# Routed two-layer experts: first layer computed turned, with W1 streamed per tile, and 23 tiles for 24

### What does this kernel compute?

```python
def _L2_ffn_ref(x, Wr, br, W1, b1, W2, b2):
    D_MODEL, D_FF, N_EXP = (256, 1024, 8)
    xf = x.reshape(-1, D)                                   # 2048 x 256
    logits = xf @ Wr.T + br
    expert_idx = jnp.argmax(logits, axis=-1)
    h = jax.nn.relu(jnp.einsum('td,efd->etf', xf, W1) + b1[:, None, :])
    y = jnp.einsum('etf,edf->etd', h, W2) + b2[:, None, :]
    out = y[expert_idx, jnp.arange(xf.shape[0])]
```

### Which lines change?

W1 becomes the stationary operand and the turned tokens stream past it: 16 matmuls of 128 columns give the hidden layer already turned, in two PSUM banks per buffer, from which ScalarE rectifies directly. The transposes of the hidden rows and VectorE's copy go away. W1 is no longer held whole in SBUF: SyncE reads each tile's expert number and loads that expert's W1 (1 MB) into one of two buffers, once the tile before the last is through its first layer. W2 stays in SBUF. The number of tiles is 23, the most that 2048 tokens of eight experts can fill. Regions of the arena are laid out anew (left out here: the views of later stages that move with them).

```diff
-NT2 = T + E2
+NT2 = T + E2 - 1
...
-        W1 = arena[:, 0:E2 * C * F2].rearrange("p (e n) -> p e n", e=E2)
-        W2 = arena[:, E2 * C * F2:].rearrange("p (e n) -> p e n", e=E2)
+        W1 = arena[:, 8192:8192 + 2 * C * F2].rearrange("p (u n) -> p u n", u=2)
+        W2 = arena[:, 16384:].rearrange("p (e n) -> p e n", e=E2)
...
+        def hidden_bank(u, half):
+
+            return bank[2 + 2 * u + half]
+
         def expert_tiles_sync(sp):
...
+            def load_weight(i, u):
+                e = sp.value_load(route[5]["expert"][0:1, bass.ds(i, 1)], min_val=0, max_val=E2 - 1)
+                sp.dma_start(W1[:, u].rearrange("p (c n) -> p c n", c=C), weight(d["W1"][bass.ds(e * D, D), :])).then_inc(w1_tile[u], 16)
+
+            sp.wait_ge(*expert_ready.at(5, 1))
+            load_weight(0, 0)
+            load_weight(1, 1)
             sp.wait_ge(*scattered.at(5, T * 16))
             load(0, 0)
             load(1, 1)
...
                 load(q + 2, u)
+                sp.wait_ge(*hidden_done.at(5, 2 * q + 2))
+                load_weight(q + 2, u)
...
-            def hidden(i, u, e):
+            def hidden(i, u, turn):
+
                 pe.wait_ge(*inT_ready.at(5, i + 1))
-                for h in range(2):
+                pe.wait_ge(w1_tile[u], 16 * turn + 16)
+                for k in range(8):
                     for c in range(C):
-                        ins = pe.matmul(bank[2 + h], xinT[:, u, c * P:(c + 1) * P],
-                                        W1[:, e, c * F2 + h * 512:c * F2 + h * 512 + 512] if isinstance(e, int) else
-                                        arena[:, bass.ds(e * (C * F2) + (c * F2 + h * 512), 512)],
-                                        start=(c == 0), stop=(c == C - 1))
-                ins.then_inc(hidden_done.sem, 1)
-
-            def turn_hidden(i, u):
-                pe.wait_ge(hpre_copied, i + 1)
-                for k in range(8):
-                    ins = pe.transpose(bank[4 + k // 4][:, k % 4 * P:(k % 4 + 1) * P], hpre[:, u, k * P:(k + 1) * P], ident[:])
+                        ins = pe.matmul(hidden_bank(u, k // 4)[:, k % 4 * P:(k % 4 + 1) * P],
+                                        W1[:, u, c * F2 + k * P:c * F2 + (k + 1) * P],
+                                        xinT[:, u, c * P:(c + 1) * P], start=(c == 0), stop=(c == C - 1))
                     if k % 4 == 3:
-                        ins.then_inc(hidden_turned.sem, 1)
+                        ins.then_inc(hidden_done.sem, 1)
 
             def output(i, u, e):
                 pe.wait_ge(h_act, (i + 1) * 2)
+                if not isinstance(i, int) or i >= 2:
+                    pe.wait_ge(*out_ready.at(5, i - 1))
...
-            pe.wait_ge(expert5_loaded, 2 * E2 * 16)
+            pe.wait_ge(expert5_loaded, E2 * 16)
             def step(i, u, turn):
 
-                now, ahead = expert_of(i), expert_of(i + 1)
-                hidden(i + 1, 1 - u, ahead)
+                hidden(i + 1, 1 - u, turn - 1 + u)
                 turn_in(u, turn)
-                output(i, u, now)
-                turn_hidden(i + 1, 1 - u)
+                output(i, u, expert_of(i))
...
-            hidden(NT2 - 1, 1, expert_of(NT2 - 1))
-            output(NT2 - 2, 0, expert_of(NT2 - 2))
-            turn_hidden(NT2 - 1, 1)
-            output(NT2 - 1, 1, expert_of(NT2 - 1))
+            hidden(NT2 - 1, 0, NT2 // 2)
+            output(NT2 - 2, 1, expert_of(NT2 - 2))
+            output(NT2 - 1, 0, expert_of(NT2 - 1))
...
-                        act.wait_ge(*hidden_turned.at(5, 2 * i + k // 4 + 1))
-                    ins = act.activation(hact[:, u, k * P:(k + 1) * P], bank[4 + k // 4][:, k % 4 * P:(k % 4 + 1) * P],
+                        act.wait_ge(*hidden_done.at(5, 2 * i + k // 4 + 1))
+                    ins = act.activation(hact[:, u, k * P:(k + 1) * P], hidden_bank(u, k // 4)[:, k % 4 * P:(k % 4 + 1) * P],
                                          ACT.Relu, bias=b1col[:, bass.ds(e * 8 + k, 1)])
...
-            def copy_hidden(i, u):
-                dve.wait_ge(*hidden_done.at(5, i + 1))
-                dve.tensor_copy(hpre[:, u], psum[:, 2:4].rearrange("p b n -> p (b n)")).then_inc(hpre_copied, 1)
...
                 for e in range(E2):
-                    sp.dma_start(W1[:, e].rearrange("p (c n) -> p c n", c=C), weight(d["W1"][e * D:(e + 1) * D])).then_inc(expert5_loaded, 16)
                     sp.dma_start(W2[:, e].rearrange("p (k n) -> p k n", n=D), weight(d["W2"][e * F2:(e + 1) * F2])).then_inc(expert5_loaded, 16)
                 expert_tiles_sync(sp)
```

More of the change, by code:

```diff
@@ L243, in build @@
         br5 = side[:, 4184:4184 + E2]
-        hpre = xn[:].rearrange("p g t d -> p (g t d)")[:, 0:2048].rearrange("p (u n) -> p u n", u=2)
         hact = xn[:].rearrange("p g t d -> p (g t d)")[:, 2048:4096].rearrange("p (u n) -> p u n", u=2)
         gathered5 = side[:, 0:T * D].rearrange("p (k d) -> p k d", d=D)
-        used[0] = 24576
+        used[0] = 0
         w6 = carve(3 * C * D).rearrange("p (w c n) -> p w c n", w=3, c=C)
@@ L262, in build @@
         col6 = carve(2 * 4 * GT).rearrange("p (u k t) -> p u k t", u=2, k=4)
-        GU = arena[:, 0:E4 * C * 2 * F4].rearrange("p (e c n) -> p e c n", e=E4, c=C)
-        DOWN0 = E4 * C * 2 * F4
+        GU0, DOWN0, TAIL = 16384, 8192, 0
+        GU = arena[:, GU0:GU0 + E4 * C * 2 * F4].rearrange("p (e c n) -> p e c n", e=E4, c=C)
         DW = arena[:, DOWN0:DOWN0 + E4 * D].rearrange("p (e n) -> p e n", e=E4)
-        TAIL = DOWN0 + E4 * D
         sgate = side[:, 0:C * FS].rearrange("p (c n) -> p c n", c=C)
@@ L276, in build @@
             region.rearrange("p (c n) -> p c n", c=C)
-            for region in (arena[:, TAIL - 2048:TAIL - 1024], arena[:, TAIL - 1024:TAIL], side[:, 3200:4224])]
-        hshared = arena[:, 30184:30184 + 2048].rearrange("p (h n) -> p h n", n=GN)
+            for region in (arena[:, GU0 - 2048:GU0 - 1024], arena[:, GU0 - 1024:GU0], side[:, 3200:4224])]
+        hshared = arena[:, 5608:5608 + 2048].rearrange("p (h n) -> p h n", n=GN)
         xn_flat = xn[:].rearrange("p g t d -> p (g t d)")
@@ L282, in build @@
         qout = xnT[:].rearrange("p u c n -> p (u c n)").rearrange("p (u n) -> p u n", u=2)
[L283 to L286, removed]
+        qtanh = arena[:, 4096:5120].rearrange("p (u t n) -> p u t n", u=2, t=4)
+        qhid = arena[:, 5120:6144].rearrange("p (u t n) -> p u t n", u=2, t=4)
+        qhidT = arena[:, 6144:7168].rearrange("p (u n) -> p u n", u=2)
+        gathered7 = arena[:, GU0:GU0 + T * K4 * D].rearrange("p (t k d) -> p t k d", t=T, k=K4)
         before = sb("before", [P, P], BF16)
@@ L322, in build @@
                 tiles_b=part(P // 2, BF16),
-                passed=part(NT_ // 2, BF16),
+                passed=part((NT_ + 1) // 2, BF16),
                 expert=part(NT_, I32) if s_ == 7 else sb(f"expert{s_}", [1, NT_], I32)[:],
@@ L481, in build @@
         expert5_loaded = sem("expert5_loaded")
+        w1_tile = [sem(f"w1_tile{u}") for u in range(2)]
         logits_done, logits_read, hot_ready = (series(k, {s: G for s in (5, 7)}) for k in ("logits_done", "logits_read", "hot_ready"))
@@ L488, in build @@
         scattered = series("scattered", {5: 16 * T, 7: 16 * T * 4})
-        in_loaded = [series(f"in_loaded{u}", {5: 8 * NT2, 7: 32 * NQ}) for u in range(2)]
+        in_loaded = [series(f"in_loaded{u}", {5: 16 * ((NT2 + 1 - u) // 2), 7: 32 * NQ}) for u in range(2)]
         rowid_made = sem("rowid_made")
@@ L495, in build @@
         in_turned, inT_ready = (series(k, {5: NT2, 7: 2 * NQ}) for k in ("in_turned", "inT_ready"))
-        hidden_done, out_done, out_ready = (series(k, {5: NT2, 7: NQ}) for k in ("hidden_done", "out_done", "out_ready"))
-        hidden_turned = series("hidden_turned", {5: 2 * NT2, 7: NQ})
-        hpre_copied, h_act = sem("hpre_copied"), sem("h_act")
+        hidden_done = series("hidden_done", {5: 2 * NT2, 7: NQ})
+        out_done, out_ready = (series(k, {5: NT2, 7: NQ}) for k in ("out_done", "out_ready"))
+        hidden_turned = series("hidden_turned", {7: NQ})
+        h_act = sem("h_act")
         extras5_ready, rowid5_made = (sem(k) for k in ("extras5_ready", "rowid5_made"))
@@ L507, in build @@
         wr7_loaded = sem("wr7_loaded")
-        sent = [series(f"sent{u}", {5: 16 * NT2 // 2, 7: 16 * 4 * NQ // 2}) for u in range(2)]
+        sent = [series(f"sent{u}", {5: 16 * ((NT2 + 1 - u) // 2), 7: 16 * 4 * NQ // 2}) for u in range(2)]
         w6_loaded, max_found, max_turned, max_diag, max_spread, w6_rounded, kp_done, kp_ready, ctx6_done, ctx6_ready = (
@@ L775, in route_tensor @@
             pe.wait_ge(*passed_ready.at(s, 1))
-            pe.matmul(bank[7][0:1, 0:r["NT"]], ones_bf[0:E, 0:1], r["passed"][0:E], start=True,
+            pe.matmul(bank[7][0:1, 0:r["NT"]], ones_bf[0:E, 0:1], r["passed"][0:E, 0:r["NT"]], start=True,
                       stop=True).then_inc(expert_done.sem, 1)
@@ L832, in route_vector @@
             ch.settle()
```

(79 more changed lines are left out.)

### What did one profiled run look like?

The page is one execution under the profiler, slowest core; times in us unless marked ns, Lnnn a source line. Parts: engine busy times, 40 slices in busy tenths (PEclk is TensorE's granted clock), DMA queues, the critical chain, the costliest instruction groups (busy, mean ns, idle before and its releaser), DMA issues.

```text
span 1545.4 us, 18867 instructions
## 1 busy us (share of the span) xinstructions
PE 1297.7 (84%) x6050; PEld 760.5 (49%) x6051; DVE 771.4 (50%) x2122; ACT 437.5 (28%) x842; POOL 290.6 (19%) x310
## 2 busy tenths in 40 slices
PE   5999999999348799899998639999768889799993
PEld 3534334334234344444443526667545555688862
DVE  7373573563964255556652502222266563255546
ACT  2212212212052244435434103333132211233320
POOL 2100100100121000000000031111011555155550
PEclk9999999999677699999998569999875689899997
DMA  9999992000100000000100851110106622355536
GB/s 314 338 337 330 330 334 87 0 0 0 30 25 1 1 1 1 0 1 1 31 1 1 309 196 34 34 34 29 64 31 208 204 83 89 98 160 158 157 120 263
DMA packets 136659, 171.35 MB, mean 111 GB/s; under 512 B 8464, under 2 KB 124944, under 8 KB 136464
## 3 DMA queue, kind: packets, MB, share of 16 engines
q1 hardware_dynamic: 126992, 143.81, 30.2%
q0 software_dynamic: 9600, 26.65, 4.8%
HBM read 68.11 MB, written 102.32 MB: 110 GB/s over the span
## 4 chain that ended last, share of the span: by engine, by line
PE 69%; DVE 16%; ACT 4%; DMA 3%; issue 3%; POOL 3%; SPq 2%; DVEq 0%; ACTq 0%; POOLq 0%
PE psum L1873 11%; PE psum L1212 5%; PE psum L1196 5%; PE psum L2046 5%; PE psum L1000 5%; PE psum L2102 3%; PE psum L1864 2%; PE psum L1017 2%; DVE arena L2626 2%; DVE arena L2448 2%; PE psum L2079 2%; PE psum L2032 2%; PE psum L2126 2%; PE psum L1901 2%; POOL xs L870 2%
## 5 line engine op out<-in xcount | busy, mean ns | idle before, releaser
L1873 PE MATMUL psum<-arena 128*128 128x512 f32 x432 | 206.4, 617 | 0.0
L2626 DVE TENSOR_REDUCE arena<-psum 128x4 f32<-128x616 f32 x128 | 102.1, 798 | 126.9 <-PE psum L2046 125.6
L2046 PE MATMUL psum<-arena 32*128 32x308 f32 x512 | 112.0, 516 | 24.2 <-DVE arena L2626 22.9
L1873 PEld LDWEIGHTS psum<-arena 128*128 128x128 f32 x432 | 79.0, 195 | 97.8 <-issue 97.8
L1140 POOL DMA_INDIRECT ys<-xnT,arena x96 | 92.1, 960 | 104.6 <-DVE xnT L1106 82.1
L2220 ACT ACTIVATE arena<-psum,arena 128x512 f32<-128x512 f32 x72 | 49.1, 686 | 192.0 <-PE psum L1873 180.1
L2334 ACT ACTIVATE arena<-psum 128x2048 f32<-128x2048 f32 x40 | 75.0, 1874 | 76.9 <-PE psum L2083 59.9
L1000 PE MATMUL psum<-arena,xn 128*128 x384 | 90.7, 390 | 1.4 <-ACT xn L1051 0.9
L1212 PE MATMUL psum<-arena,xn 128*128 x384 | 88.6, 385 | 2.0 <-ACT xn L1258 2.0
L1196 PE MATMUL psum<-arena,side 128*128 x192 | 88.1, 602 | 1.0 <-ACT side L1251 0.6
L2046 PEld LDWEIGHTS psum<-arena 32*128 32x128 f32 x512 | 41.9, 200 | 92.1 <-DVE arena L2626 61.4
(11 more groups left out here) (397 smaller groups left out, 2245.8 us busy)
## 6 DMA issues: line engine op xcount, KB each, us to landing
xs<-zeros SPq DMA_DIRECT2D x8, 8576.0 KB, 59.5
arena<-in_W SPq DMA_DIRECT2D x16, 1024.0 KB, 14.0
xn<-xs SPq DMA_DIRECT2D x96, 134.0 KB, 2.3
arena<-in_gate_up SPq DMA_DIRECT2D x4, 2048.0 KB, 15.7
arena<-ys SPq DMA_DIRECT2D x4, 2048.0 KB, 15.3
arena<-in_down SPq DMA_DIRECT2D x4, 1024.0 KB, 15.4
xs<-zeros SPq DMA_DIRECT2D x1, 3120.0 KB, 16.4
side<-xs SPq DMA_DIRECT2D x24, 130.0 KB, 2.2
```

The costliest lines, as they stand in the source:

```text
L1873: ins = pe.matmul(bank[dict(hn=4, r=5, z=6, xn=7)[k]][:], lhs[:, cols], r, start=(start and n == 0), stop=(stop and n == len(w) - 1))
L2046: ins = pe.matmul(bank[4 + i][:, 0:2 * M].rearrange("p (h m) -> p h m", h=2), qhT[rows, n % 3, c, t * P:(t + 1) * P], keys[rows, l, c, b, ...
L2626: dve.tensor_reduce(neg[:, n % 2, t, 2 * pair:2 * pair + 2, 2 * c:2 * c + 2], psum[:, 4:6, 0:2 * M].rearrange("p b (h m) -> p b h m", h=2) ...
```

### How long did it take before?

| | |
|---|---|
| time, median of 3 runs | 1556.6 us (1555.96 to 1561.25) |
| profiled execution | 1547.12 us, span 1545.4 us |
| granted TensorE clock over the span | 0.888 of full |
| TensorE busy | 1297.7 us, 84% of the span |
| share of TensorE in the chain of work that ended last | 69% |
| first layer's matmuls (L1196) | 88.1 us, 192 instructions |
| second layer's matmuls (L1212) | 88.6 us, 384 instructions |
| transposes of the hidden rows (L1205) | 24.9 us, 192 instructions |
| VectorE's copy of the hidden rows (L1277) | 29.4 us, 24 instructions |
| the stretch 912 to 1100 us | TensorE busy 186.37 of 188.00 us, granted clock 0.99, DMA share 0.11 |

### What happened to the run time?

The kernel now needs 1.6% less time.

The kernel after the change takes 1535.25 us (median of 4, 1531.43 to 1537.4) against 1556.28 us (median of 4, 1555.66 to 1561.25) for the kernel before in the same comparison: ratio 0.9835, 95% interval 0.9801 to 0.9868. A second comparison on another occasion gave 1530.11 against 1558.29 us, ratio 0.9843 (0.9765 to 0.992). So the gain is about 1.6%, 21 and 28 us by the medians.

A forecast was written before the change was run, and what follows sets the result against it. The prediction took TensorE to set the pace of the routed experts. Savings of 13 us in the periods, 8 for the tile and 5 at the end, less about 1 at the first tile, gave -25 us: 1531 us, range 1522 to 1545.

The forecast's parts named there:

- The steady tile: Routed experts, steady state: a tile takes 7.4 us instead of 7.99, saving 13 us over 22 periods.
- The tile that falls away: Routed experts: one tile fewer saves 8 us more.
- The end: Last second layer of the routed experts: no wait for transposes and rectification, 3.46 for 5.42 us, saving 5 us.
- The start: First tile of the routed experts: gives back about 1 us.
- The stream of W1: Routed experts: loading 1 MB a tile lands in 5.1 us at best and should stay hidden behind over 10 us.
- The clock: TensorE in the routed experts: the clock should stay full, since the columns are as dense as before.
- The way to a slower kernel: First layer: loads not hidden or clock falling, passes 0.224 us, tile 10.8 us, +50 us, about 1606 us; chance of slower 0.06.

### Why was the prediction right in direction and size, and where its terms missed?

The main cause: TensorE sets the pace of the expert stage in both kernels (busy for 195.6 of 199.2 us before, for 168.7 of 169.2 us after), and the change takes 29.9 us of work and waits off it: 0.74 us in each tile, because the transposes of the hidden rows (0.87 us) fall away and the first layer costs only 0.13 us more, one whole tile, and the waits at the start and the end of the stage, at the end with passes at the reduced clock. A second profile of the kernel after gave 168.9 us. The forecast for the kernel was 1531 us, 25 us less; measured were 1535 and 1530 us, 21 and 28 us less than the kernel before in the two comparisons.

- **The steady tile.** The forecast was 7.4 us for 7.99, from first-layer passes of 0.115 us. Measured were 7.24 us for 7.97: 32 passes in 3.57 us, 0.112 us each, 0.22 us of input transposes, 3.46 us of second layer. The term was undersized: 13 us forecast, as 22 periods of 0.6; measured were 21 x 0.738 = 15.5 us, since with one tile fewer 21 periods are left. Most of the miss in a period is the price of the pass: 32 x 0.115 = 3.68 us against 3.57, the rest is rounding. The pass had been priced by the busy time of a block of sixteen one-column passes, 1.84 us, which runs 0.14 us past the start of the next block. By the distance to that start, 1.70 us, it would have been 0.106 us, a little too little; the measured pass lies between the two.
- **The tile that falls away.** One tile fewer was forecast to save 8 us. With 24 tiles put back and the first layer left turned, the expert stage was 7.7 us longer, so of the 30 us by which the stage got shorter about a quarter is the tile, and 22.5 us are the turned first layer and the order that follows from it.
- **The end.** The forecast was 5 us; measured were 4.9. Before, the last second layer waited for transposes and rectification and then took 5.42 us at a granted clock of 0.69. Now it follows its neighbour at once, the two together in 6.92 us.
- **The start.** This step failed: the forecast had the first tile give back 1 us, without a row for it, and it gained 1.6 us. Its first layer did get slower, 5.63 us for 5.29, both at the reduced clock (granted 0.66 and 0.70). What was overlooked is that before, from the end of the first tile's first layer to the start of the next tile's, 2.73 us passed, most of it VectorE's copy (1.24 us) and the transposes that waited for it (1.09 us); after the change 0.69 us pass there.
- **The stream of W1.** The forecast was that the load of 1 MB of W1 for each tile stays hidden behind more than 10 us. In the steady state SyncE issued a load 10.0 us before TensorE used it (936.48 and 946.51 us); for the third tile it was only 7.35 us (924.67 and 932.02), and TensorE did not wait there either. With W1 loaded only once, so that later tiles use the wrong weights, the stage took 168.91 us, with the stream 168.90. It is hidden entirely, and the DMA share of 0.50 for 0.11 in the stage costs nothing there.
- **The clock.** The forecast was that it stays full. From 930 to 1080 us the granted clock was 1.00. The way to a slower kernel, weight loads that don't hide or a fallen clock and so passes of 0.22 us, did not come about.
- **What the sum did not hold.** The stage gained 30 us, not 25, and the kernel 21 to 28. The forecast took the rest of the kernel as unmoved. In the profiles the rest moved by some microseconds: the expert stage began at 912.2 and 912.5 us in two profiles of the kernel before, and at 918.2, 914.6, 915.0 and 915.7 us in four of kernels with the change, though TensorE's work ahead of it is the same. Part of that arises near 49 us, in a block of sixteen passes of 512 columns that took 8.6 and 8.7 us before (granted clock 0.83 in the first) and 9.4 to 10.2 us after (0.69 in the first). Another 3 us arise later, in two of the four: from the first matmul of line L2126 of the kernel before, near 565 us, or of the same line after, to the router's first matmul 292.3 and 292.2 us passed before, and 295.3, 292.3, 292.3 and 295.1 us after. With so few profiles it stays open whether this belongs to the change. So the nearness of the forecast to the measured time is in part luck, as two misses cancel: 5 us too little in the stage, and some microseconds elsewhere that were not forecast.
- **What the first pair of profiles seemed to say.** The first profiled executions of the two kernels (1547.12 and 1535.77 us) lie only 11 us apart, because the loop over quads of tiles in the last block took 13 us longer and the expert stage began 6 us later in the profile after. The kernel before, unchanged, showed both: its input transposes in that loop span 160.9 us in one profile and 172.8 in another, beside 173.9 and 172.2 in two profiles of the kernel after. In the short execution TensorE waited 3 times for that loop's loads, in the others 13 to 16 times. So the 13 us need no change to come about. How often either kernel has a short execution is not shown.

### What carries over to other kernels?

In a stage where one engine is busy from end to end, the gain of a change can be summed up from what it takes off that engine, and most of it can be read from one period of the chain. Making a product already turned, with the weights stationary, removes the transposes of the product and the copy ahead of them at the price of more weight loads; here 32 loads beside 128 columns each cost 0.13 us more than 8 loads beside 512. Count the first and the last turn of the loop separately: here they gave 6.5 of the 29.9 us together. And before a stretch that the change does not touch is charged to it, profile the unchanged kernel a second time.

### What did the runs show of the hardware?

A pass of 128 columns with its own float32 weight load of 128 x 128 costs 3.57 / 32 = 0.112 us at the full clock. The columns alone take about 0.108 us by an estimate from this case, a quarter of a 512-column pass (3.44 / 8 = 0.430 us in the kernel before). The loads alone follow each other at about 0.106 us, by one-column passes in the kernel after, at a granted clock of 1.00:

```profile
58.83 1.84 PE L1832 MATMUL psum<-ones,arena 128*128 128x1 f32 x16
60.53 2.82 PE L1867 MATMUL psum<-arena 128*128 128x512 f32 x6
```

Sixteen passes start within 60.53 - 58.83 = 1.70 us. Load and columns thus overlap almost wholly: one after the other they would take 0.214 us. The first layer's own rows in the kernel after show it too, loads (PEld) and matmuls side by side:

```profile
1047.57 3.76 PEld L1212 LDWEIGHTS psum<-side,arena 128*128 128x128 f32 x32
1047.78 3.73 PE L1212 MATMUL psum<-side,arena 128*128 128x128 f32 x32
```

The page "TensorE: Matmul & The Clock Gate" of the Trainium skill, section "LDWEIGHTS (loading the stationary operand)", gives a load as columns / 1.2 ns, by which 107 ns is the estimate for 128 columns; the pace of 106 ns at the full clock agrees with it, while the trace's row of one load by itself reads 0.19 us. The same page of the Trainium skill, section "The mechanism", says in one sentence that a load overlaps with matmuls in flight only where the row groups differ, and in another that a load into the background weight buffer is pulled ahead of them too. Here loads and matmuls both take all 128 rows and the pass still costs 0.112 us, so the measurement decides against the first sentence for this case; which buffer a load goes to, no run here shows.
